# Two ones-times-diagonal products of a transformer decoder block, made as two fp32r products each

### What does this kernel compute?

```python
def _channel_attention(qm, km, vm, scale):       # b n c, 4 heads of d = 128 channels
    scores = jnp.einsum('bhdn,bhen->bhde', qh, kh) * scale
    attn = jax.nn.softmax(scores, axis=-1)
    out = jnp.einsum('bhde,bhen->bhdn', attn, vh)
...
x = _layernorm(x + _L0_attn_ref(x, ...))          # linear attention, 16 heads
att_global = _channel_attention(x * wqg + bqg, ctx * wkg + bkg, ctx * wvg + bvg, scale)
att_local  = _channel_attention(x * wql + bql, ctx * wkl + bkl, ctx * wvl + bvl, scale)
x = _layernorm(x + 2.0 * (att_global + att_local) * wp + bp)
x = _layernorm(x + _L0_ffn_ref(x, ...))           # one expert of 8 per sequence, top 1
```

### What does the change do?

The column is split into a high part, rounded to fp32r, and a low part, the column less the high part. The diagonal tile has both, in fp32r, and doubles. A copy of ones in fp32r is made once. Each of the two fp32 products becomes two fp32r products that add up in the same PSUM bank. The single tile `diag` serves both columns, and GpSimd has a wait more ahead of each use.

```diff
+        diag = sb("diag", [P, 2, XH, P], F32R)
...
-        diag = sb("diag", [P, XH, P])
...
-        ident, ones = sb("ident", [P, P]), sb("ones", [P, P])
+        ident, ones, ones_r = sb("ident", [P, P]), sb("ones", [P, P]), sb("ones_r", [P, P], F32R)
...
+        parts = sb("parts", [P, 2, XH])
...
-            def diagonal(col, done):
-                pool.tensor_tensor(diag[:, :, :], ident[:, :].unsqueeze(1).broadcast_to([P, XH, P]),
-                                   col[:, :].unsqueeze(2).broadcast_to([P, XH, P]), ALU.mult).then_inc(done, 1)
+            def diagonal(col, n, done):
+                pool.tensor_copy(parts[:, 0, :].bitcast(F32R), col[:, :]).then_inc(high_done, 1)
+                pool.wait_ge(high_done, n + 1)
+                pool.tensor_tensor(parts[:, 1, :], col[:, :], parts[:, 0, :], ALU.subtract).then_inc(low_done, 1)
+                pool.wait_ge(low_done, n + 1)
+                pool.tensor_tensor(diag[:, :, :, :].rearrange("p s h e -> p (s h) e"),
+                                   ident[:, :].unsqueeze(1).broadcast_to([P, 2 * XH, P]),
+                                   parts[:, :, :].rearrange("p s h -> p (s h)").unsqueeze(2).broadcast_to([P, 2 * XH, P]),
+                                   ALU.mult).then_inc(done, 1)
...
-                    diagonal(k_all2, diag2_done)
+                    pool.wait_ge(diag_done, c + 1)
+                    diagonal(k_all2, 2 * c + 1, diag2_done)
...
-                    diagonal(c_col, diag_done)
+                    if (due := upto(a - 1, 1, 1)) is not None:
+                        pool.wait_ge(diag2_done, due)
+                    diagonal(c_col, 2 * a, diag_done)
...
+                    act.activation(ones_r[:, :], ones[:, :], ACT.Copy).then_inc(masks_done, 1)
...
-                pe.matmul(by_head, ones[:, :], diag[:, :, :], start=True, stop=True).then_inc(c_mm, 1)
+                pe.matmul(by_head, ones_r[:, :], diag[:, 0, :, :], start=True, stop=False)
+                pe.matmul(by_head, ones_r[:, :], diag[:, 1, :, :], start=False, stop=True).then_inc(c_mm, 1)
...
-                pe.matmul(by_head, ones[:, :], diag[:, :, :], start=True, stop=True).then_inc(kb_mm, 1)
+                pe.matmul(by_head, ones_r[:, :], diag[:, 0, :, :], start=True, stop=False)
+                pe.matmul(by_head, ones_r[:, :], diag[:, 1, :, :], start=False, stop=True).then_inc(kb_mm, 1)
```

More of the change, by code:

```diff
@@ L149, in build @@
         x1_done, x2_done, norm_done = sem("x1_done"), sem("x2_done"), sem("norm_done")
+        high_done, low_done = sem("high_done"), sem("low_done")
         g_mm, sx_mm, c_mm, cb_done = sem("g_mm"), sem("sx_mm"), sem("c_mm"), sem("cb_done")
@@ L481, in mix @@
                     act.wait_ge(made, MADE)
+                    act.activation(ones_r[:, :], ones[:, :], ACT.Copy).then_inc(masks_done, 1)
                     act.activation(head_all[:, :, :], head_mask, ACT.Copy).then_inc(masks_done, 1)
                     act.activation(rden_all[:, :], zeros, ACT.Copy).then_inc(masks_done, 1)
-                    act.wait_ge(masks_done, 2)
+                    act.wait_ge(masks_done, 3)
                 if h == 19 and inside(c):
@@ L770, in mix @@
                     dve.wait_ge(consts_in, 16 * 3)
-                    dve.wait_ge(masks_done, 2)
+                    dve.wait_ge(masks_done, 3)
                 if i == 0 and h in JOB_AT:
@@ L1068, in mix @@
                         pe.wait_ge(consts_in, 16 * 3)
-                        pe.wait_ge(masks_done, 2)
+                        pe.wait_ge(masks_done, 3)
                     denominator(a)
```

### Where does the old version spend its time?

One profiled execution on the slowest core, in us unless ns is written; L12 is line 12 of the kernel. 1 busy time (PEld: TensorE's weight loads), 2 busy tenths in 40 slices (PEclk: granted clock), 3 DMA queues, 4 the chain that ended last, 5 costly groups with the idle time before them and its releaser, 6 DMA issues.

```text
span 2459.6 us, 33255 instructions
## 1 busy us (share of the span) xinstructions
PE 2387.3 (97%) x11584; PEld 1977.4 (80%) x11584; DVE 1737.4 (71%) x2721; ACT 1148.0 (47%) x1920; POOL 560.8 (23%) x452
## 2 busy tenths in 40 slices
PE   6779999999999999999999999999999999999997
PEld 5558888888888888888888888888888888888786
DVE  6667777686876768677686876768677686876553
ACT  4334445444554454545444544454545544544543
POOL 2231312312132122312312132122312312132210
PEclk9889999999999999999999999999999999999999
DMA  7333425244343433525344343443524334232331
GB/s 275 115 133 122 174 89 185 99 137 159 103 173 106 145 143 120 193 86 180 108 135 161 102 173 108 139 149 120 189 90 174 114 130 167 96 136 91 103 108 68
DMA packets 83400, 331.85 MB, mean 135 GB/s; under 512 B 11810, under 2 KB 11810, under 8 KB 72738
## 3 DMA queue, kind: packets, MB, share of 16 engines
q1 hardware_dynamic: 83234, 329.72, 39.0%
HBM read 306.61 MB, written 23.07 MB: 134 GB/s over the span
## 4 chain that ended last, share of the span: by engine, by line
PE 94%; DVE 2%; ACT 1%; issue 1%; DMA 1%; POOL 1%; ACTq 0%; POOLq 0%; DVEq 0%; SPq 0%
PE acc L1040 28%; PE h_ps L1024 10%; PE h_ps L1026 9%; PE h_ps L1025 9%; PE m L862 7%; PE m L890 7%; PE m L891 7%; PE m L892 7%; PE m L942 2%; PE m L996 2%; PE m L901 2%; PE m L1010 1%; PE m L914 1%; PE m L964 1%; PE m L949 1%
## 5 line engine op out<-in xcount | busy, mean ns | idle before, releaser
L763 DVE TENSOR_TENSOR h_lo<-hid,h_hi 128x512 fp32r<-128x512 f32 x256 | 299.6, 1170 | 266.5 <-ACT h_hi L434 266.0
L429 ACT ACTIVATE hid<-h_ps,b 128x512 f32<-128x512 f32 x256 | 176.4, 689 | 605.9 <-PE h_ps L1026 605.1
L1024 PE MATMUL h_ps<-x2T_hi,we_hi 128*128 128x512 f32 x1024 | 412.4, 403 | 1.7 <-DVE x2T_lo L749 1.3
L1040 PE MATMUL acc<-we_hi,h_hi 128*128 128x512 f32 x1024 | 413.1, 403 | 0.0
L1026 PE MATMUL h_ps<-x2T_hi,we_lo 128*128 128x512 f32 x1024 | 399.6, 390 | 0.0
L1040 PE MATMUL acc<-we_hi,h_lo 128*128 128x512 f32 x1024 | 399.3, 390 | 0.0
L1040 PE MATMUL acc<-we_lo,h_hi 128*128 128x512 f32 x1024 | 399.1, 390 | 0.0
L1025 PE MATMUL h_ps<-x2T_lo,we_hi 128*128 128x512 f32 x1024 | 398.9, 390 | 0.0
L376 ACT ACTIVATE e_f<-m,sb_qkv,scale 128x512 f32<-128x512 f32 x128 | 99.7, 779 | 550.2 <-PE m L892 550.2
L755 DVE TENSOR_TENSOR we_lo<-raw,we_hi 128x1024 fp32r<-128x1024 f32 x256 | 326.9, 1277 | 23.0 <-ACT we_hi L419 22.8
L890 PE MATMUL m<-xT_hi,wq 128*128 128x512 f32 x768 | 304.9, 397 | 17.6 <-DVE wq L545 11.4
(11 more groups left out here) (128 smaller groups left out, 3739.1 us busy)
## 6 DMA issues: line engine op xcount, KB each, us to landing
raw<-in_w SPq DMA_DIRECT2D x256, 512.0 KB, 3.9
wq<-wq_scratch SPq DMA_DIRECT2D x180, 512.0 KB, 3.3
xT_raw<-in_xT SPq DMA_DIRECT2D x16, 1024.0 KB, 4.8
x<-in_x_tok SPq DMA_DIRECT2D x16, 1024.0 KB, 5.5
ctx_T<-in_ctxT SPq DMA_DIRECT2D x16, 1024.0 KB, 8.2
ctx_tok<-in_ctx_tok SPq DMA_DIRECT2D x16, 1024.0 KB, 6.3
out_dram<-x SPq DMA_DIRECT2D x16, 1024.0 KB, 4.8
wq_scratch<-wq SPq DMA_DIRECT2D x12, 512.0 KB, 4.1
```

The lines of the kernel that those rows point to most:

```text
L429: act.activation(hid[:, f % 2, :], H_PS[:, :], ACT.Relu, bias=b1[:, b % 2, f:f + 1]).then_inc(h_done, 1)
L763: dve.tensor_tensor(h_lo[:, f % 2, :], hid[:, f % 2, :], h_hi[:, f % 2, :].bitcast(F32), ALU.subtract).then_inc(hlo_done, 1)
L1024: pe.matmul(H_PS[:, :], we_hi[:, g % NW, js], x2T_hi[:, j, :], start=(j == 0), stop=False)
L1040: last = pe.matmul(acc[t][:, :], hx[:, f % 2, ts], wx[:, g % NW, C:], start=(f == 0 and n == 0), stop=(f == FC - 1 and n == 2))
```

### How fast was the old version?

| what | value |
|---|---|
| time, median of 3 runs | 2460.48 us (2459.77 to 2462.58) |
| the profiled execution | 2461.27 us, span 2459.6 us |
| granted TensorE clock, mean | 0.988 of full speed |
| TensorE (PE) busy | 2387.3 us, 97% of the span |
| VectorE (DVE) busy | 1737.4 us, 71% |
| ScalarE (ACT) busy | 1148.0 us, 47% |
| GpSimd (POOL) busy | 560.8 us, 23% |
| chain that ended last | PE 94%, DVE 2%, ACT 1%, issue 1%, DMA 1%, POOL 1% |

### What did the forecast say?

The prediction took TensorE, busy 97% of the span, as the bound: 32 products at 0.42 us save 13.5 us at most, less about 0.5 us for the start and the copy of ones, giving 2447.5 us, between 2444.5 and 2452 us.

### Faster or slower?

About level: a run takes 0.46% less time than it did.

| | before | after |
|---|---|---|
| time, median of 6 runs each | 2460.96 us (2459.2 to 2462.58) | 2449.95 us (2447.66 to 2451.48) |
| ratio | | 0.9954, interval 0.9943 to 0.9964 |
| profiled execution, span | 2459.6 us | 2449.8 us |
| TensorE busy | 2387.3 us | 2377.6 us |
| VectorE busy | 1737.4 us | 1750.2 us |

The account below looks back on a forecast made before the run.

Parts of the forecast that it names:

- 0.42 us saved on each of 32 products: In TensorE's queue: an fp32 product costs 0.88 us, two fp32r products 0.45 us; 13.5 us saved at most.
- The slack of GpSimd: Between GpSimd's diagonal and TensorE's product: 11.8 us of slack for 2 us more work, so no new wait expected.
- VectorE gets no work: On VectorE, 71% busy: the change adds no work there; no size given.
- its rival: Slower GpSimd delays second product or hidden layer's low parts: 0.8 us lost per product, 2472 us; chance of slower 0.02.
- The milder rival: Further on, half of the gain turns into TensorE waits on ScalarE and VectorE: 2454 us; no chance of its own.
- the 0.5 us taken off for the start: First sequence's ragged start, where other engines hold TensorE up, and ScalarE's copy of ones: about 0.5 us less gain.

### Why was the prediction right, and where its terms were off?

**The main cause: the products cost TensorE less time in a queue that is never empty.** Forecast were 13 us of gain, from 0.42 us saved on each of 32 products in a kernel where TensorE is busy 97% of the span (in the steady part 1982.7 of 1984.0 us); 11.0 us were measured (2460.96 to 2449.95 us, ratio 0.9954). The traces show the step as it was argued. One fp32 product cost 0.88 us from start to start, the two fp32r products 0.45, at the 0.227 us at which the large matmuls follow each other. Between 271 and 2255 us of the kernel before, 26 of the products gained 11.46 us, 0.44 each, a little more than forecast. Where TensorE's change was made alone, on one diagonal, the same stretch gained 11.47 us; where GpSimd's was made alone, with the fp32 products kept, it lost 0.15 us and the kernel took 2461.95 us. With one fp32r product in place of two, the low part left out, the kernel took 2443.43 us, and every product left out was worth 0.224 us. GpSimd's part brought none of the gain. The trace agrees here with the Trainium skill, "FP8 and Floating Point Precision", section "TensorE Precision Notes": true FP32 takes four passes through the array. The fp32 product cost 3.9 times the start-to-start time of one fp32r product, and two for one leaves half.

**The slack of GpSimd was read right for its own consumer.** The prediction set the diagonal at 2.2 us, 3 us with the small operations, against 11.8 us of slack. In the step that was looked at it took 2.34 us, 2.95 us with them, and was ready 9.9 us ahead of its product. No product waited for a diagonal.

**The step that failed: "VectorE gets no work", so no new wait.** VectorE got no work, but it was held. GpSimd's diagonal now runs into the time of the hidden layer's low part (what the fp32r high part leaves over, made by VectorE). In 15 steps that operation took 2.39 us in place of 0.68, and each time it ended 0.55 us after the diagonal did. Beforehand the diagonal of 1.08 us had held a shorter operation of the attention weights: their mean fell from 444 to 349 ns, and that of the low parts rose from 1170 to 1270 ns. In the steady steps the hold fits into VectorE's slack. In the last sequence's step, with no QKV work for TensorE to do meanwhile, TensorE waited 1.55 us for the low part, where it had waited 0.37 us for the attention weights in the kernel before. The 1.55 us are also there with GpSimd's longer work alone, and not with TensorE's change alone. Net they cost 0.9 us: measured between the same operations, that stretch lost 0.94 us with GpSimd's work alone, and lost 0.49 us in the full change where it gained 0.40 with TensorE's change alone. The prediction had named this way (low parts that come late) as its rival, but in every step and at 0.8 us a product, which it put at 2472 us (its figures give 2472.6); a wait came of it in one of the pipeline's 19 steps. The hold agrees with the Trainium skill, "SBUF — State Buffer", section "Who interferes with whom": a VectorE instruction with two SBUF inputs contends with a GpSimd instruction that reads SBUF, the port pair that they share is an exclusive lock, and the order of issue decides who blocks. The low part reads two tiles, `hid` and `h_hi`, and ended 0.55 us after the diagonal, which fits a full hold and not a slowing in proportion. No run here tells this lock from another cause of the hold.

**Half of what the last two products save went too.** The milder rival, in which half of the gain turns into waits of TensorE on ScalarE and VectorE further on, came true for two of the 32 products. They stand in the last sequence's step and save 0.84 us; with TensorE's change alone 0.40 of it arrived. TensorE's wait for VectorE's `x` behind them grew from 0.74 to 1.23 us. With one product in place of two it grew to 1.43 us: where another engine sets the time, TensorE's saving becomes waiting.

**What was not in the sum: the clock.** In the trace of the changed kernel TensorE ran at half clock (1.2 GHz in place of 2.4, granted 0.50 in the row) from 2315.5 us on, for 3.4 us, shortly behind a wait of 1.39 us for GpSimd's sum over the tokens. This took 1.6 us; the kernel before has the wait but in its trace no half clock. With the last sequence's means one slot later the wait and the half clock were both gone. The kernel took 2447.04 us, 2.9 us less, and of the 3.2 us that the stretch around the sum then gained on the changed kernel, 1.66 were the wait. Whether the change itself makes the half clock likelier is open: it stood in two of the five traces with the wait, both of kernels with two fp32r products. The start differs between the traces too, and its clock with it. Over the first 200 us it was granted at 0.85 to 0.89 in the six traces. The two kernels with the highest, 0.88 and 0.89, reached the steady part 2.8 and 3.3 us ahead of the kernel before (0.87); the three at 0.85 and 0.86 lay between 1.2 us behind it and 0.4 ahead, though each of them had four shorter products in that stretch. Among runs with the same mean clock over the whole span the gain is 11.5 us (0.987: medians 2461.7 of four runs and 2450.2 of three) and 11.1 us (0.989: 2459.1 of four and 2448.0 of two).

**The sum again, with what was measured.** 26 products at 0.44 us are 11.5 us. The late wait for the low part takes 0.9 us, and the last two products give back 0.4: 11.0 us. That this meets the difference of the medians so closely is partly luck. The two traces are only 9.8 us apart, since the changed kernel's has the half clock, and how many of its other executions have it isn't known. Left out of the sum are the four products ahead of 271 us, 1.7 us at 0.42 each, of which the prediction had counted 1.2. The start moved by more than that from trace to trace, so neither they nor the 0.5 us taken off for the start can be told from it.

### What carries over to other kernels?

Where one engine's queue is never empty, the start-to-start time of an instruction times its count is a good forecast of what its removal brings: here it held to 0.02 us a product, in the stretch where the queue was full. Ask of every operation that gets longer on GpSimd not only who waits for its result, but which VectorE operations with two inputs in SBUF will be issued while it runs (here the low part, which took 2.39 us for 0.68), and look for the harm in the first and last steps, where the other engine has nothing else to do. When the effect is half a per cent, compare traces stretch by stretch between the same operations, since start and clock move the end by as much as the terms in question.

### What did the runs show of the hardware?

- A VectorE operation on 128x512 that takes 0.68 us took 2.39 us when issued 0.5 us after GpSimd's 2.34 us operation had begun: it ended 0.55 us behind it. VectorE's record shows the hold as busy time of the held operation, not as idle time ahead of it.
- Writing fp32r in place of fp32 did not slow GpSimd: the diagonal of 128x512 took 1.08 us for `k_all` and 1.04 us for `c_col` in both. In the changed kernel, with 128x1024, every one of the 16 of `c_col` took 1.90 us and every one of `k_all` 2.34 or 2.35 us. The difference grew from 0.04 to 0.44 us; no run isolates why.
